# A fused two-layer attention kernel: u's products trail the row tiles by two blocks, the last ones stand around the turned maxima, and matmuls that nobody reads go

## The diff under test

u of block i is made after the row tiles of block i + 2; u of block 6 stands after the loop, before the turned maxima, and u of block 7 behind them, ahead of the first scores. ScalarE and VectorE take u of blocks 0 to 3 two loop steps later. The matmuls that nobody reads are gone. Nothing else is touched: `take_u(2)` and `take_u(3)` still follow `maximum(0)` on VectorE.

```diff
-WARM_FROM, ROW_WARM = 20, 1
+U_LAG = 2
@@ row_tile, TensorE
-                for _ in range(ROW_WARM if WARM_FROM <= k < FIRST_ROWS else 0):
-                    eng.matmul(row_bank(k), qs[0:STACK, 0:P], keys[0:STACK, at(c)], start=True, stop=True)
@@ opening, TensorE
                 for s in range(SUB):
                     row_tile(k)
                     k += 1
-                for s in range(SUB):
-                    project_u(i, s)
+                if i >= U_LAG:
+                    for s in range(SUB):
+                        project_u(i - U_LAG, s)
+            for s in range(SUB):
+                project_u(NBLK - 2, s)
             eng.wait_ge(ident_ok, 2)
             eng.wait_ge(zeroed, ZEROED)
             eng.wait_ge(ks_ones, 1)
             turn_max(0)
+            for s in range(SUB):
+                project_u(NBLK - 1, s)
             for t in range(AHEAD):
                 scores(t)
@@ opening, ScalarE
-                if i in (2, 4):
-                    split_u(i // 2 - 1)
+                if i in (2 + U_LAG, 4 + U_LAG):
+                    split_u((i - U_LAG) // 2 - 1)
```

## The computation

```python
# layer 0, x is (4, 256, 4096) after reshape
q = einsum('dc,bcn->bdn', q_weight, x); k = einsum('dc,bcn->bdn', k_weight, x)   # d = 32
v = einsum('oc,bcn->bon', v_weight, x)                                           # o = 256
attn = softmax(einsum('bdi,bdj->bij', q, k), axis=-1)
x = gamma0 * einsum('bcj,bij->bci', v, attn) + x
# layer 1, on the x of layer 0
f, g, h = wf x + bf, wg x + bg, wh x + bh                                        # 32 rows each
x0 = einsum('bck,bqk->bcq', h, softmax(einsum('bcq,bck->bqk', f, g), axis=-1))
x = (wv x0 + bv) * gamma1 + x
```

## The kernel as it stood

| | before |
|---|---|
| time, median of 3 | 621.93 us |
| span of the profiled execution, slowest core | 619.2 us |
| spans of the eight cores | 613.6 to 619.2 us |
| mean granted TensorE clock of the cores | 0.981 to 0.991 |
| TensorE matmuls busy | 588.0 us (95%) |
| VectorE, ScalarE, GpSimd busy | 455.3, 458.7, 421.1 us |

### One profiled run, no edit

The page is one execution under the profiler, slowest core; times in us unless marked ns, Lnnn a source line. Parts: engine busy times, 40 slices in busy tenths (PEclk is TensorE's granted clock), DMA queues, the critical chain, the costliest instruction groups (busy, mean ns, idle before and its releaser), DMA issues.

```text
span 619.2 us, 7880 instructions; the slowest of 8 cores (613.6 to 619.2 us)
## 1 busy us (share of the span) xinstructions
PE 588.0 (95%) x2562; PEld 395.6 (64%) x2562; DVE 455.3 (74%) x760; ACT 458.7 (74%) x991; POOL 421.1 (68%) x344
## 2 busy tenths in 40 slices
PE   7998999999989999998999999899989999999896
PEld 3776777676757777776777777678647344444332
DVE  2887898878697798579778788579767767777331
ACT  2987889998889999889989977866646445445561
POOL 3279997982669587769888755764738528457591
PEclk9998999999999999999999999999998989999997
DMA  8910000000000000000000000000000000000001
GB/s 234 323 49 1 0 1 1 1 0 2 1 0 1 1 2 1 0 2 0 1 1 1 1 1 0 1 2 1 1 1 0 1 0 2 18 17 18 17 19 50
DMA packets 5031, 11.92 MB, mean 19 GB/s; under 512 B 800, under 2 KB 1152, under 8 KB 4480
## 3 DMA queue, kind: packets, MB, share of 16 engines
q1 hardware_dynamic: 4992, 11.44, 5.9%
HBM read 9.34 MB, written 2.10 MB: 18 GB/s over the span
## 4 chain that ended last, share of the span: by engine, by line
PE 76%; DVE 10%; ACT 6%; issue 3%; POOL 2%; DMA 1%; SPq 0%; POOLq 0%; ACTq 0%
PE mx L606 11%; PE acc_own L654 8%; PE rest L750 8%; PE acc_own L655 8%; PE st L634 8%; PE acc_own L656 7%; DVE negmax L1053 5%; PE rest L671 4%; PE rest L672 4%; PE st L726 3%; PE acc_own L726 2%; PE st L563 2%; PE acc_own L577 2%; PE rest L680 2%; ACT mx L892 2%
## 5 line engine op out<-in xcount | busy, mean ns | idle before, releaser
L532 POOL TENSOR_TENSOR p_lo<-e_t,p_hi 128x512 fp32r<-128x512 f32 x220 | 286.8, 1323 | 109.0 <-DVE p_hi L1088 79.1
L1053 DVE TENSOR_REDUCE negmax<-mx 128x1 f32<-128x512 f32 (+1 forms) x344 | 235.6, 698 | 100.8 <-PE mx L606 96.6
L927 ACT ACTIVATE e_t<-st 128x512 f32<-128x512 f32 x256 | 154.1, 604 | 29.9 <-PE st L634 29.3
L892 ACT ACTIVATE mx<-mx,negmax 128x512 f32<-128x512 f32 (+1 forms) x216 | 147.9, 685 | 37.8 <-DVE negmax L1053 36.2
L606 PE MATMUL mx<-k_stack,q_stack 96*128 96x512 f32 x336 | 136.9, 426 | 7.4 <-ACT mx L892 4.9
L541 POOL TENSOR_TENSOR s<-e 128x512 f32<-128x512 f32 x64 | 82.0, 1309 | 48.3 <-PE rest L756 45.8
L1088 DVE TENSOR_REDUCE p_hi<-e_t 128x512 fp32r<-128x512 f32 x160 | 108.1, 677 | 5.4 <-ACT e_t L927 4.9
L654 PE MATMUL acc_own<-p_hi,xt_hi 128*128 128x512 f32 x256 | 107.4, 419 | 1.1 <-DVE y L1111 1.0
L634 PE MATMUL st<-q_stack,k_stack 98*128 98x512 f32 x256 | 104.1, 408 | 2.7 <-ACT e_t L927 2.0
L655 PE MATMUL acc_own<-p_hi,xt_lo 128*128 128x512 f32 x256 | 101.2, 395 | 0.0
L656 PE MATMUL acc_own<-p_lo,xt_hi 128*128 128x512 f32 x256 | 100.9, 394 | 0.0
(11 more groups left out here) (137 smaller groups left out, 671.5 us busy)
## 6 DMA issues: line engine op xcount, KB each, us to landing
xt_raw<-in_xt SPq DMA_DIRECT2D x4, 1024.0 KB, 18.7
x_own<-in_x SPq DMA_DIRECT2D x4, 512.0 KB, 9.9
x_oth<-in_x SPq DMA_DIRECT2D x4, 512.0 KB, 10.4
out<-y SPq DMA_DIRECT2D x8, 256.0 KB, 2.4
w_vn_sb<-in_w_vn SPq DMA_DIRECT2D x1, 256.0 KB, 5.8
w_v_sb<-in_w_v SPq DMA_DIRECT2D x1, 256.0 KB, 16.9
w_all_sb<-in_w_all SPq DMA_DIRECT2D x1, 224.0 KB, 3.5
w_fgh_sb<-in_w_fgh SPq DMA_DIRECT2D x1, 96.0 KB, 8.7
```

The costliest lines, as they stand in the source:

```text
L532: eng.tensor_tensor(p_lo[:, t % RING, :], e_t[:, t % RING, :], p_hi[:, t % RING, :].bitcast(F32), ALU.subtract).then_inc(lo_ok["pool"], 1)
L892: eng.activation(row_bank(k), row_bank(k), ACT.Exp, bias=negmax[:, kind, s, c:c + 1], accum_out=lpart[:, kind, s, c:c + 1]).then_inc(rowsu ...
L927: eng.activation(e_t[:, t % RING, :], st[:, t % 2, :], ACT.Exp).then_inc(exp_ok, 1)
L1053: eng.tensor_reduce(negmax[:, maxima_of(unit), s, c:c + 1], row_bank(k), AX.X if unit != NOWN else AX.XY, ALU.max, negate=True)\
```

## Measured

The edit cost 1.1% of the run time.

The kernel after takes 628.69 us (median of four executions, 624.64 to 631.82), the kernel before in the same comparison 621.97 us: the ratio is 1.0106, 95% interval 1.0070 to 1.0141. The prediction said 621.2 us, with 622.7 us as its upper end. In the comparisons further down, executions in which a whole die ran at a lower clock are left out of the ratios and of the medians given here.

A forecast was written before the change was run, and what follows sets the result against it. The prediction took ScalarE and VectorE to bound the opening, so little of TensorE's freed time would stay. It summed 621.9 - 0.3 (opening) - 0.4 (clock) = 621.2 us, range 619.6 to 622.7.

The forecast's parts named there:

- What bounds the opening: Opening: TensorE is freed, but ScalarE and VectorE won't follow; the freed time is nearly all given back, 0.1 to 0.5 us stays.
- The unread matmuls: Opening, TensorE: removing the matmuls nobody reads was counted as taking four microseconds out from ahead of the last row tile.
- The end of the last row tile near 40 us: End of the opening: TensorE alone could end its last row tile near 40 us instead of 46.
- The last maxima 1.2 us earlier: End of the opening: joined maximum and last row sum about 1.2 us earlier, turn starting near 47.4 us instead of 48.6.
- u's split: Between the last two groups of row tiles: ScalarE's split of u, 0.7 us, and VectorE's behind it hold back the last maxima.
- u of the last block behind the turn: Behind the turn: u of block 7 takes TensorE 1.75 us where 0.68 was idle; first score near 49.8 us against 49.9.
- VectorE's last take of u: Ahead of the first sums: it waits for block 7's products and ends near 51.3 us, where it did before.
- The clock: Stretch from 48 us: u fills the gap, so the clock's fall may come later or be shorter; counted as 0.4 us gained.
- the fall before the first sums: In the kernel before, the clock fell to 1.2 GHz at about 52.9 us for some 3 us, costing about 1.6 us of work.
- the way to the other side: Last row tiles: clock falls already there or stays down longer, and late u holds the first sums: 623.3 us; slower given 0.11.

## Looking back

### Why the prediction was wrong

**The main cause.** The kernel takes 1.1% longer because on some cores TensorE's clock falls from 2.4 to 1.2 GHz near 41 us, among the row tiles of block 6 that no unread matmul fills any more, and because the lag of u puts four blocks of u, the last row tiles and the turn behind that place. On core 5 of the profiled execution the clock was low from 41.5 to 65.4 us, a block of u took 3.5 instead of 1.9 us, and the eleventh score of the main loop came 59.9 us behind the first row tile, where all cores of before have 52.4 to 53.5 us. TensorE was what the others waited for: ScalarE had done its last row sum at 49.4 us, and the turn of the maxima started only at 53.7 us. It takes both parts. With the lag kept and the twelve unread matmuls back the ratio to the kernel before was 1.0021 (0.9996 to 1.0047); with the unread matmuls gone and no lag 1.0024 (0.9998 to 1.0050); with both 1.0106 (1.0070 to 1.0141), and in a second comparison 1.0085 (1.0036 to 1.0134). With both, and all of u ahead of the turn, it was 1.0144 (1.0123 to 1.0166), so the place of the last u behind the turn is not the cause. Four unread matmuls in block 6 alone brought it back to 1.0024 (1.0001 to 1.0046), and not one of eight cores fell between 30 and 47 us, against six of eight without them.

**What bounds the opening: right in kind.** Of the time that is freed on TensorE the prediction gave little to the end of the opening, as ScalarE and VectorE wouldn't follow. On cores without an early fall the turn came 34.0 to 34.1 us behind the first row tile, before 34.2 to 34.4. The unread matmuls were counted at four microseconds; a row tile starts about 0.23 us behind its unread matmul, so the twelve took some 2.7 us. The end of the last row tile near 40 us that the prediction drew from this fits 2.7 us, not four, and nothing further hung on the term.

**The last maxima 1.2 us earlier: mis-sized.** It was about 0.15 us on the cores whose clock held. With the unread matmuls gone and no lag, the turn did come 0.8 us earlier, at 33.4 us, so the lag gives some 0.65 us of that back. The prediction saw that u's split now stands between the last two groups of row tiles and counted its 0.7 us. It costs more, as VectorE waits for ScalarE's half, and ScalarE then for the next maximum. Core 7 after, VectorE and ScalarE:

```profile
44.93 0.75 DVE L1037 TENSOR_TENSOR u_st<-acc_own,u_st 128x256 fp32r<-128x256 f32 x2 [1.61 <-ACT u_st L888]
...
46.31 0.66 ACT L895 ACTIVATE mx<-mx,negmax 128x512 f32<-128x512 f32 x1 [1.42 <-DVE negmax L1056]
```

VectorE idles for 1.61 us ahead of its part and ScalarE for 1.42 us behind its own.

**u of the last block behind the turn: right in kind.** The prediction had the first score some 1.1 us further behind the turn. It was 0.87 us further on the cores whose clock held (2.16 us from turn to score, before 1.29), and as the turn hardly moved, the first score came 0.7 us later than before (36.2 against 35.5), where 0.1 us earlier was forecast. VectorE's last take of u, which the first sums wait for, was to end when it did before. On core 7 it ended 38.1 us behind the first row tile, before 36.9. On a core that kept its clock (core 2) the eleventh score was none the later for it: 51.7 us.

**The clock: the step that failed.** The prediction took only the fall before the first sums into its sum and hoped for 0.4 us, as u would fill the gap. It read that fall from core 7, where it lasted 3.4 us; on the seven other cores of before it lasted 6.8 us. The gain came on single cores: core 2 never fell in the opening, and its eleventh score stood at 51.7 us. On cores 0 and 1 the fall came all the same and the eleventh score stood at 54.4 to 54.5 us. A fall among the bare row tiles was put at nothing in the sum and named only as the way to the other side, with 623.3 us, some 2 us above the forecast. It struck two of eight cores in the profiled execution of the first comparison and six of eight in that of the second. Its price was some 7 us on each of those cores: with the early fall alone they ended 607.2 to 607.3 us behind their first row tile, where seven cores of before ended 600.1 to 600.9 us behind (the eighth, 604.8, had two long late falls). What sets the price is how much work is queued behind the fall that TensorE itself must get through.

The Trainium skill, TensorE: Matmul & The Clock Gate, section "A second HAM failure mode: psum-queue depth-cycling", tells of a kernel in which TensorE "micro-idles between MM groups frequently enough" that its clock swings between its two levels. The trace agrees in kind: ahead of the fall on core 5 stood waits of 0.17 us for row sums, and TensorE was busy for 3.56 of the 4 us from 37.5 to 41.5 us, where it was busy without a gap before.

**Why some cores and not others.** This stays open. Core 2 was busy for 3.57 of the 4 us that lie as far behind its first row tile, and it kept 2.4 GHz; core 5 was busy for 3.56 and fell:

```profile
37.00:41.00 4.00, 3.57 (x22) 2.57 (x21) 3.94 (x8) 3.59 (x10) 3.38 (x5) 1.00 0.01 2
40.00:44.00 4.00, 3.60 (x22) 2.65 (x21) 2.98 (x5) 3.55 (x13) 3.69 (x5) 1.00 0.00 0
```

So the fall is a risk per core and execution, and with eight cores the slowest one nearly always meets it or the late falls near 463 and 494 us: in all ten executions of the kernel after that are counted here some core had a mean clock of 0.978 or less. The same page of the Trainium skill, section "What's actually happening", calls the rise of the clock at a kernel's start "run-variable", as the monitor that grants it runs free of the kernel. The falls here vary in the same way, since equal work on two cores came out both ways.

### What to carry to other kernels

Before matmuls that look useless are taken out, read where TensorE would wait in their place and what is queued behind: a fall of the clock costs as much as the work behind it that no wait can hide, so short products moved behind a thin stretch raise the price of a fall there. Two parts of a change that each measured 0.2%, with intervals that reach down to no cost at all, cost about 1% together. Read all cores and several executions, as a single profile may show two fallen cores or six.

### What the runs showed of the hardware that was not expected

TensorE can be busy all the time and stay at 1.2 GHz. From 52 to 58 us core 5 of the kernel after ran products of 64 columns, the turn and the start of the first score without a gap, with the clock at half:

```profile
52.00:58.00 6.00, 6.00 (x30) 5.98 (x30) 0.16 (x1) 0.59 (x1) 0.00 (x0) 0.50 0.01 3
```

It rose at 65.4 us, after row tiles and sums of 512 columns from 61.9 us on. No wait longer than 0.18 us stood ahead of an early fall that is shown here.

In the kernels with the lag, single cores also fell at 24 to 26 us for 3.4 us, where the first bare row tiles wait: six of the 40 profiled cores (one in each of the two executions of the kernel after, two each with the unread matmuls back from tile 20 or in block 6 only). Where no fall near 41 us followed, that put the first score 1.7 us later. None of the 24 profiled cores of the kernels without the lag fell there.
